# Two convolution taps in one matmul, and B and C rows made one state ahead, in the scan of a four-layer image network

## The edit

The convolution had four matmuls of 64 input rows, one for each tap. Now rows 64 to 127 of the input tile hold the same channels one pixel further, so that one matmul of 128 rows applies two taps and two matmuls do the work; the second half of the tile is filled by a second load. The two matmuls stand one state apart (at states 0 and 1, where all four stood at state 1). The C rows get two PSUM banks in place of one. TensorE issues the B and C matmuls of state n+1 before it adds up state n, and those of the next unit's state 0 before it adds up the last state and projects. The product dt x by x of the next unit moves from the end of softplus to the wait for the projection.

```diff
@@ -346,9 +347,9 @@
 
 
 
-    wx = s.sb("wx", [PAIR, P])
-    conv_row = s.sb("conv_row", [PAIR, D_CONV, P])
-    wconv = s.sb("wconv", [PAIR, D_CONV, P])
+    wx = s.sb("wx", [2 * PAIR, P])
+    conv_row = s.sb("conv_row", [2 * PAIR, TAP_PAIRS, P])
+    wconv = s.sb("wconv", [2 * PAIR, TAP_PAIRS, P])
...
-    xnc = s.sb("xnc", [PAIR, 2, LEFT + SCAN])
+    xnc = s.sb("xnc", [2 * PAIR, 2, LEFT + SCAN])
+    one_on = slice(PAIR, 2 * PAIR)
...
-    ps_c = s.ps("ps_c", [P, SUB, BANK])
+    ps_c = s.ps("ps_c", [P, 2, BANK])
...
@@ -419,7 +421,9 @@
                          (wdt_out, w["wdt_out"]), (wbc, w["wbc"]), (wout, w["wout"]), (pick_wide, w["pick"]),
                          (ident, w["ident"]), (col, w["col"]), (a_log, w["a_log"])):
             sp.dma_start(dst[:] if dst is not pick_wide else dst, src).then_inc(weights_loaded, 16)
-        sp.dma_start(xnc[:, 0, :], xn[bass.ds(image * C, PAIR), 0:LEFT + SCAN]).then_inc(xn_loaded[0], 16)
+        sp.dma_start(xnc[0:PAIR, 0, :], xn[bass.ds(image * C, PAIR), 0:LEFT + SCAN]).then_inc(xn_loaded[0], 16)
+        sp.dma_start(xnc[one_on, 0, 0:LEFT + SCAN - 1],
+                     xn[bass.ds(image * C, PAIR), 1:LEFT + SCAN]).then_inc(xn_loaded[0], 16)
 
         def unit(r, c, last_round):
             m = r * SCANS + c + 1
@@ -427,8 +431,10 @@
 
             sp.wait_ge(yout_ready, m)
             row = image * C + r * PAIR + (PAIR if c == SCANS - 1 else 0)
-            sp.dma_start(xnc[:, 1 - j, :],
+            sp.dma_start(xnc[0:PAIR, 1 - j, :],
                          xn[bass.ds(row, PAIR), nxt * SCAN:nxt * SCAN + LEFT + SCAN]).then_inc(xn_loaded[1 - j], 16)
+            sp.dma_start(xnc[one_on, 1 - j, 0:LEFT + SCAN - 1],
+                         xn[bass.ds(row, PAIR), nxt * SCAN + 1:nxt * SCAN + LEFT + SCAN]).then_inc(xn_loaded[1 - j], 16)
             sp.wait_ge(yout_ready, m + 1)
             sp.dma_start(ym[bass.ds(image * C + r * PAIR, PAIR), c * SCAN:(c + 1) * SCAN],
                          yout[:, j, :]).then_inc(stored[j], 16)
@@ -438,36 +444,36 @@
             sp.wait_ge(carried, STATES * (PAIRS * SCANS + 1))
             for j in range(2):
                 sp.wait_ge(stored[j], 16 * (PAIRS * SCANS // 2 + 1))
-            sp.wait_ge(xn_loaded[0], 16 * (PAIRS * SCANS // 2 + 1))
+            sp.wait_ge(xn_loaded[0], 32 * (PAIRS * SCANS // 2 + 1))
         return None, unit, end
 
     def stage_count(r, c):
 
-        return r * SCANS + c + 1, (r * (SCANS // 2) + c // 2 + 1) * 16
+        return r * SCANS + c + 1, (r * (SCANS // 2) + c // 2 + 1) * 32
 
     def tensor(pe):
         pe.wait_ge(weights_loaded, 16 * 11)
         nc.tensor.matmul(ps_stage[:, 0, 0:P], wdt_in[:, :], wdt_out[:, :], start=True, stop=True).then_inc(wdt_product, 1)
-        pe.wait_ge(weights_made, D_CONV + 1)
+        pe.wait_ge(weights_made, TAP_PAIRS + 1)
         pe.wait_ge(pick_made, 1)
 
         def conv(r, c):
             n, loaded = stage_count(r, c)
             pe.wait_ge(xn_loaded[c % 2], loaded)
             pe.wait_ge(yout_ready, n - 1 if r is not 0 or c else 1)
-            for b in range(SUB):
-                for k in range(D_CONV):
-                    last = nc.tensor.matmul(ps_stage[:, b, :], wconv[:, k, :],
-                                            xnc[:, c % 2, k + b * BANK:k + (b + 1) * BANK], start=k == 0,
-                                            stop=k == D_CONV - 1)
-            last.then_inc(conv_ready, 1)
+            nc.tensor.matmul(ps_stage[:, 0, :], wconv[:, 0, :], xnc[:, c % 2, 0:BANK], start=True, stop=False)
+
+        def conv_rest(r, c):
+            nc.tensor.matmul(ps_stage[:, 0, :], wconv[:, 1, :], xnc[:, c % 2, 2:2 + BANK], start=False,
+                             stop=True).then_inc(conv_ready, 1)
 
         def gate(r, c):
             n, _ = stage_count(r, c)
             pe.wait_ge(xc_ready, n)
             for b in range(SUB):
                 last = nc.tensor.matmul(ps_stage[:, b, :], wz[:, :],
-                                        xnc[:, c % 2, LEFT + b * BANK:LEFT + (b + 1) * BANK], start=True, stop=True)
+                                        xnc[0:PAIR, c % 2, LEFT + b * BANK:LEFT + (b + 1) * BANK], start=True,
+                                        stop=True)
             last.then_inc(z_ready, 1)
 
...
@@ -506,26 +512,40 @@
                                         start=n == 0, stop=n == STATES - 1)
             last.then_inc(summed, 1)
 
-        for part in (conv, gate, step_size, inputs, outputs):
+        def give_input(r, c, n):
+            pe.wait_ge(scanned, (r * SCANS + c) * STATES + n + 1 + DA_SLOTS - 2)
+            spread(drive[:, n % 2, :], n, 0, c % 2).then_inc(b_ready, 1)
+
+        def give_output(r, c, n):
+            if r is not 0 or c or n:
+                pe.wait_ge(read_ready, (r * SCANS + c) * STATES + n)
+            spread(ps_c[:, n % 2, :], n, 1, c % 2).then_inc(c_ready, 1)
+
+        for part in (conv, conv_rest, gate, step_size, inputs, outputs):
             part(0, 0)
+        pe.wait_ge(mid_ready, 2)
+        pe.wait_ge(low_ready, 2)
+        give_input(0, 0, 0)
+        give_output(0, 0, 0)
 
         def unit(r, c, last_round):
-            pe.wait_ge(mid_ready, (r * SCANS + c + 1) * 2)
-            pe.wait_ge(low_ready, (r * SCANS + c + 1) * 2)
-            for n in range(STATES):
-                q = (r * SCANS + c) * STATES + n + 1
-                pe.wait_ge(scanned, q + DA_SLOTS - 2)
-                spread(drive[:, n % 2, :], n, 0, c % 2).then_inc(b_ready, 1)
-                pe.wait_ge(read_ready, q)
-                spread(ps_c[:, 0, :], n, 1, c % 2).then_inc(c_ready, 1)
-                if n:
-                    add_up(r, c, n - 1)
-                for at, part in ((1, conv), (3, gate), (5, step_size), (7, inputs), (11, outputs)):
+            u = r * SCANS + c + 1
+            for n in range(STATES - 1):
+                give_input(r, c, n + 1)
+                give_output(r, c, n + 1)
+                for at, part in ((0, conv), (1, conv_rest), (3, gate), (5, step_size), (7, inputs), (11, outputs)):
                     if n == at:
                         part(r, c + 1)
+                add_up(r, c, n)
+            pe.wait_ge(mid_ready, u * 2 + 1)
+            pe.wait_ge(low_ready, u * 2 + 1)
+            give_input(r, c + 1, 0)
             add_up(r, c, STATES - 1)
-            pe.wait_ge(rest_ready, (r * SCANS + c + 2) * 2)
-            pe.wait_ge(gated_ready, r * SCANS + c + 2)
+            pe.wait_ge(mid_ready, u * 2 + 2)
+            pe.wait_ge(low_ready, u * 2 + 2)
+            give_output(r, c + 1, 0)
+            pe.wait_ge(rest_ready, u * 2 + 2)
+            pe.wait_ge(gated_ready, u + 1)
             for b in range(SUB):
                 last = nc.tensor.matmul(ps_stage[0:PAIR, b, :], wout[:, :], gated[:, b * BANK:(b + 1) * BANK],
                                         start=True, stop=True)
@@ -633,6 +653,9 @@
             chain.link(nc.vector.tensor_tensor(log[:, :], log[:, :], lost[:, :], ALU.add))
             nc.vector.scalar_tensor_tensor(out=dt[:, c % 2, :], in0=dt_raw[:, :], scalar=0.0, in1=log[:, :],
                                            op0=ALU.max, op1=ALU.add).then_inc(dt_ready, 1)
+
+        def step_times_x(r, c):
+            n, _ = stage_count(r, c)
             dve.wait_ge(dt_ready, n)
             chain.link(nc.vector.tensor_tensor(dtx[:, c % 2, :], dt[:, c % 2, :], xc[:, c % 2, :], ALU.mult))
 
@@ -687,7 +711,7 @@
                 dve.wait_ge(c_ready, q)
                 if n >= 2:
                     dve.wait_ge(summed, q - 2)
-                nc.vector.tensor_tensor(ab(read[:, i, :]), ab(state[:, i, :]), ps_c[:, :, :],
+                nc.vector.tensor_tensor(ab(read[:, i, :]), ab(state[:, i, :]), ps_c[:, i:i + 1, :],
                                         ALU.mult).then_inc(read_ready, 1)
                 for at, part in zip((9, 10, 12, 13, 15), parts):
                     if n == at:
@@ -696,9 +720,10 @@
             chain.link(nc.vector.scalar_tensor_tensor(out=ab(gated[:, :]), in0=ab(xc[:, j, :]), scalar=d_param,
                                                       in1=ps_y[:, :, :], op0=ALU.mult, op1=ALU.add))
             nc.vector.tensor_tensor(gated[:, :], gated[:, :], zs[:, j, :], ALU.mult).then_inc(gated_ready, 1)
+            step_times_x(r, c + 1)
             dve.wait_ge(projected, m)
             dve.wait_ge(stored[j], (r * (SCANS // 2) + c // 2 + 1) * 16)
-            nc.vector.scalar_tensor_tensor(out=ab(yout[:, j, :]), in0=ab(xnc[:, j, LEFT:]), scalar=skip[0:PAIR],
+            nc.vector.scalar_tensor_tensor(out=ab(yout[:, j, :]), in0=ab(xnc[0:PAIR, j, LEFT:]), scalar=skip[0:PAIR],
                                            in1=ps_stage[0:PAIR, :, :], op0=ALU.mult,
                                            op1=ALU.add).then_inc(yout_ready, 1)
@@ -730,8 +755,9 @@
             for n in range(STATES):
                 pick[part * STATE_ROWS + q * STATES + n, n, q * D_INNER:(q + 1) * D_INNER] = 1
     return {
```

(11 more changed lines are left out.)

## The computation

```python
xc_t = jax.lax.conv_general_dilated(xc_t, conv_w, window_strides=(1,), padding=[(D_CONV - 1, 0)], feature_group_count=D_INNER, ...)  # D_CONV = 4
xc = jax.nn.silu((xc_t + conv_b[None, :, None]).transpose(0, 2, 1))
x_dbl = xc @ x_proj_w.T
dt, Bc, Cc = jnp.split(x_dbl, [DT_RANK, DT_RANK + D_STATE], axis=-1)     # D_STATE = 16
dt = jax.nn.softplus(dt @ dt_proj_w.T + dt_proj_b)

def step(h, inp):
    dt_t, B_t, C_t, x_t = inp
    h = h * jnp.exp(dt_t[:, :, None] * A) + (dt_t * x_t)[:, :, None] * B_t[:, None, :]
    y = jnp.einsum('nds,ns->nd', h, C_t)
    return (h, y)
...
y = ys.transpose(1, 0, 2) + xc * D_param
y = y * jax.nn.silu(z)
return y @ out_proj_w.T
```

## The kernel as it stood

| | before |
|---|---|
| time, median of 3 | 28742.94 us (28738.11 to 28756.23) |
| time of the profiled execution | 28713.87 us |
| its span | 28712.1 us |
| granted TensorE clock, mean over the span | 0.729 |
| busy: TensorE matmul / VectorE / ScalarE / GpSimd | 62% / 62% / 29% / 56% |

### One profiled run, no edit

The page is one execution under the profiler, slowest core; times in us unless marked ns, Lnnn a source line. Parts: engine busy times, 40 slices in busy tenths (PEclk is TensorE's granted clock), DMA queues, the critical chain, the costliest instruction groups (busy, mean ns, idle before and its releaser), DMA issues. The chain is left out here.

```text
span 28712.1 us, 236999 instructions
## 1 busy us (share of the span) xinstructions
PE 17836.2 (62%) x68628; PEld 9065.6 (32%) x68628; DVE 17696.0 (62%) x26254; ACT 8411.0 (29%) x14586; POOL 16030.7 (56%) x15712
## 2 busy tenths in 40 slices
PE   4665855554774555447745554586466665688756
PEld 1221411112341111224411112243233332588633
DVE  5775377765555777655557775555576665488745
ACT  3443233331122333211223332112222222233333
POOL 0000166677776666777766667777777776155400
PEclk7777566667666666676766676666687777799988
DMA  1000111111111111112111111111111112788711
GB/s 50 4 4 23 43 26 25 27 38 38 45 42 28 27 27 27 38 37 50 38 28 27 27 26 41 37 48 39 31 29 29 29 29 53 276 300 298 242 35 28
DMA packets 1154856, 1646.29 MB, mean 57 GB/s; under 512 B 390704, under 2 KB 677992, under 8 KB 1151020
## 3 DMA queue, kind: packets, MB, share of 16 engines
q0 software_dynamic: 631296, 1081.56, 15.0%
q1 hardware_dynamic: 446636, 428.42, 5.0%
q10 hardware_dynamic: 76032, 125.86, 1.1%
HBM read 1339.59 MB, written 295.10 MB: 57 GB/s over the span
## 5 line engine op out<-in xcount | busy, mean ns | idle before, releaser
L1084 POOL DMA_INDIRECT both_sample_quads<-table,both_sample_index x11664 | 11907.7, 1021 | 5017.9 <-issue 4791.9
L1084 POOL DMA_INDIRECT last_quads<-table,last_index x2880 | 2935.4, 1019 | 902.0 <-issue 877.8
L1161 PE MATMUL both_sample_ps_dense<-both_sample_parts,both_sample_hot 128*128 128x400 bf16 x12960 | 2638.5, 343 | 248.1 <-DVE both_sample_quads L1382 248.1
L1161 PE MATMUL last_ps_dense<-last_parts,last_hot 128*128 128x400 bf16 x10368 | 2087.4, 340 | 186.1 <-DVE last_quads L1382 186.1
L505 PE MATMUL both_scan_ps_y<-both_scan_read,both_scan_ident 128*128 128x512 f32 x3072 | 2126.6, 782 | 46.3 <-DVE both_scan_read L690 46.3
L1126 PE MATMUL both_sample_ps_both<-both_sample_ident,both_sample_y 128*128 128x128 f32 x192 | 66.1, 448 | 3336.2 <-DVE both_sample_y L1315 3336.2
L2060 POOL DMA_INDIRECT deform_quads<-table,deform_index x1152 | 1156.5, 1004 | 1664.1 <-issue 1083.1
L1070 POOL MEMSET both_sample_ones<- 1x128 f32 x3 | 0.6, 195 | 3457.7 <-POOLq L57 3457.7
L683 DVE TENSOR_TENSOR_SCAN both_scan_state<-both_scan_decay,both_scan_carry,both_scan_drive 128x512 f32<-128x512 f32 x1344 | 1719.7, 1280 | 270.8 <-DVE both_scan_drive L676 219.8
L497 PE MATMUL both_scan_ps_c<-both_scan_split,both_scan_pick 96*128 96x512 bf16 x1536 | 741.2, 483 | 1792.9 <-DVE both_scan_read L690 1792.3
L2206 DVE SCALAR_TENSOR_TENSOR deform_cols<-deform_quads,deform_weight,deform_cols 128x256 f32<-128x256 f32 x3456 | 1504.7, 482 | 351.6 <-ACT deform_cols L2138 306.0
(11 more groups left out here) (495 smaller groups left out, 34530.4 us busy)
## 6 DMA issues: line engine op xcount, KB each, us to landing
both_sample_quads<-table,both_sample_index POOLq DMA_INDIRECT x11664
table<-table_quads ACTq DMA_DIRECT2D x144, 512.0 KB, 3.1
table<-both_finish_room SPq DMA_DIRECT2D x108, 512.0 KB, 2.6
last_quads<-table,last_index POOLq DMA_INDIRECT x2880
deform_win<-padded SPq DMA_DIRECT2D x128, 264.0 KB, 7.0
table_win<-padded SPq DMA_DIRECT2D x144, 195.0 KB, 2.6
padded<-repad_padded SPq DMA_DIRECT2D x4, 4675.0 KB, 14.0
table<-finish_room SPq DMA_DIRECT2D x36, 512.0 KB, 2.6
```

Of the source, the lines that this page charges most:

```text
L1084: pool.indirect_dma_start(out=smp.quads[:, j, n * size:(n + 1) * size], out_offset=None, in_=table, in_offset=bass.IndirectOffsetOnAxis(ap ...
L1161: last = nc.tensor.matmul(dense.ps[u % 2][:, 0:SPOTS * GC], dense.hot[:, k % 2, c, i * P:(i + 1) * P], dense.parts[:, c, k // TRIPLE, part ...
```

## Expected

VectorE was taken to set the pace, waiting most for B rows from TensorE. About 4 us a unit gave 130 us in image 0 plus 290 us elsewhere, 420 us together: 28,320 us predicted, range 28,020 to 28,540 us.

## Measured

Change in run time: -2.1%.

The kernel with the change takes 28116.06 us, median of 4 (28112.69 to 28145.77), against 28740.53 us for the kernel before beside it: a ratio of 0.9786, 95% interval 0.9773 to 0.9798, some 624 us less. The profiled execution of the kernel after has a span of 28111.3 us and a mean granted TensorE clock of 0.741.

A forecast was written before the change was run, and what follows sets the result against it.

The forecast's parts named there:

- VectorE paces the scan and that the convolution's stall is its largest wait: Image 0's scan: VectorE sets the pace, waits most for B rows, 78.6 us in 600, nearly all one 7.4 us stall per unit.
- the stall falls from 7.4 us to about 4 us and another of 1 us, 2.4 to 3 us gained: VectorE's wait for B rows behind the convolution: halved passes, but a late second load, save only 2.4 to 3 us per unit.
- 1.2 us was taken for both: Start of a unit: issues 1.2 us apart, so the second load lands about 6 us after the unit's start.
- the other stall: The second VectorE stall forecast in each unit once the convolution's two matmuls stand a state apart, near 1 us.
- the stalls by the other preparations shrink by 0.5 us: VectorE's stalls in each unit from preparations other than the convolution: estimated to shrink by 0.5 us.
- the moved product hides 0.7 us a unit: The product dt x by x, moved to the wait for the projection: hides 0.7 us per unit.
- the gathers take back a quarter: Images 1 to 3: the tile after only two units in eight waits for gathers, leaving 96 x 4 x 0.75 = 290 us.
- The sum: Whole kernel: about 4 us a unit, 130 us in image 0 and 290 us in the others, together 420 us.

## Review

### Why the prediction was right, and which of its terms were not

**The main cause.** Halving the convolution's passes (recorded matmuls, two for each fp32 matmul) made the kernel faster. Alone, with B and C made as before, it took 526 of the some 624 us (28232.5 us). The finished kernel with four taps from one load, two at each of the states 0 and 1, took 481 us more than with two (28597.2 us). The passes stood in TensorE's program between two B matmuls, 7.19 us long, and VectorE, which sets the pace of the scan, stood still for 7.40 us in the unit read and 7.1 us in the mean of image 0, of 66 us for a unit. With four passes and nothing else changed they took 3.41 us, the stall 3.10 us. The rest of the gain is the moved product: put back it cost 140 us.

B and C a state ahead, the part that looks largest in the diff, gave nothing measurable on top of the two-tap convolution as it is built, with the convolution's two matmuls split over states 0 and 1 (ratios 0.9819 without it and 0.9834 with it, the product unmoved in both). Alone, with four taps at state 1, it was worth 235 us. What it gives with two taps that are not split was not run; the splitting begins the convolution a state earlier, ahead of its second load, and to move the two matmuls one state back made the finished kernel 63 us faster (28053.44 us). The worths do not add up: alone they make 526, 235 and 140 us, together 624. That they take from the same waits fits this, and was not shown part by part.

The Trainium skill, page "TensorEngine Tiling (Array Packing)", "The Problem", says that a contraction of 64 rows or fewer leaves the array underused. This trace agrees: with the other 64 rows filled by a second tap, not by the tiling that the page goes on to, the same convolution took 3.41 us where it took 7.19.

**That VectorE paces the scan and that the convolution's stall is its largest wait: right.** Over image 0's 32 units its wait for B rows fell from 278.7 to 94.2 us and its scan from 2085 to 1901 us. The forecast called the convolution's stalls nearly all of that wait; they were some 226 of the 278.7 us.

**That the stall falls from 7.4 us to about 4 us and another of 1 us, 2.4 to 3 us gained: too little.** One stall of 3.15 us was left in the unit read, 2.8 us a unit in the mean, so some 4.3 us were gained. The picture was right: the first matmul stood 4.80 us waiting for the second load. Two sizes were off. First, the two loads are issued 0.66 us apart and the first follows the store by 0.71 us, where 1.2 us was taken for both. The 1.2 us was read in a unit that opens a round of the loop; the next unit of the kernel before has 0.71 us:

```profile
1076.71 0.52 SPq L433 DMA_DIRECT2D ym<-first_yout  x1
1077.42 0.50 SPq L430 DMA_DIRECT2D first_xnc<-xn  x1
```

So the second load was in 4.5 us after the unit's first product, 5.1 us after the output before it began, and not about 6. Second, the other stall did not come: TensorE's granted clock was 0.50 of full speed, its lower level, from 1018.0 to 1023.8 us, and 1.00, its upper one, from 1025.0 us, after it had worked without a gap through the first convolution matmul, the adding-up and the B and C rows; and two passes of adding-up took 1.02 us there where they took 1.91 a state earlier. With the two matmuls one state later, when both loads are in, the wait for B rows is 2.8 us in the whole image, so what was left of it was the second load.

**That the stalls by the other preparations shrink by 0.5 us: too little.** They were 1.65 us a unit over image 0 and became 0.2, some 1.5 us gained. B and C made ahead do this: with that alone and four taps, 52 us of waits for B rows went out of image 0, 1.6 us a unit, and the convolution's stall stayed at 6.9 us.

**That the moved product hides 0.7 us a unit: too little.** Putting it back cost 140 us in 128 units, 1.1 us each. The product itself takes 0.69 us; of the 41 us in image 0, 20 were the wait for the projection, 12 small rises of other waits, and where the rest comes from was not found.

**Not foreseen: a new wait.** The carry is the last column of a state, which ScalarE copies for the scan of the next stretch. VectorE's wait for it rose from 4.0 to 29.1 us in image 0 and from 10.7 to 86.0 us in images 1 to 3. ScalarE works in its written order and stands at the silu of the convolution (6.62 us in the unit read), which waits for the second load, while the next carry is behind it. That is where the order's gain went in image 0: added, with the splitting, to the two-tap convolution with the product unmoved, it took 27 us of waits for B rows out of image 0 (125.2 to 98.5) and put 30 us of waits for the carry in (4.0 to 34.2). With the convolution one state later the trade is plainer still: 91 us of waits for B rows gone, 77 us of waits for the carry come. Moving the silu behind one more decay and carry took 45 us of that away and brought the time to 27984.29 us; but in image 0 25 us came back as waits for B rows and 20 us as waits for the projection, and its scan became only 3.5 us shorter.

The Trainium skill, page "ScalarE: Activation LUTs", "What ACT_TABLE_LOAD costs", gives about 1283 ns for a table load and a drain of about 1380 ns beside it. With the convolution one state later, the load behind the silu took 1.28 us and the next decay began 0.02 us after its end: these rows show no drain, and the measurement decides.

**That the gathers take back a quarter: right in size, in its way only for half.** In images 1 to 3 VectorE's wait for gathers rose by 126 us while their stretches became 413 us shorter, so 126 of some 540 us, 23%, were taken back: 4.3 us a unit gained there, 5.8 us in image 0, where no gathers run. The forecast put this in the tiles that stand between the units. There the wait rose by 66 us (221 to 286); the other 60 us are in the tiles behind the scan (1080 to 1141 us), which the forecast did not name. Why they wait longer was not followed, so that the share came out is in part luck.

**The sum.** 4 us a unit were forecast, 130 us in image 0 and 290 us in the others, 420 us in all; it was 5.8 us, 184 and 413 us, 597 of the 601 us between the two profiled executions, and 624 us by the medians. The 5.8 us in image 0 are by the waits: B rows 5.8 less, where 2.9 to 3.5 were forecast with the other preparations; projection 0.3 less, the carry 0.8 more; some 0.4 us less are not accounted for by these waits. The time fell within the forecast range, nearer its low end than the forecast itself, mostly for the waits for B rows. The new wait for the carry, put at nothing, pulled the other way and hid part of that miss.

### What to carry to other kernels

Where one engine paces and another serves it from a written order, look for the longest piece of work between two services and shorten it: a contraction that fills half the rows is the first candidate, and here it paid more than the reordering around it. Before reordering ahead, follow each engine that waits for the moved work: an engine that stands in order at one wait holds back what it should have given next, and much of the stall only changes its name. Small independent products belong into the waits that the chain cannot lose, as the one at the projection.

### What the hardware showed that was not expected

- Four passes fewer gave more than their own time. With the two-tap convolution alone the convolution took 3.8 us less and the stall was 4.3 us shorter in the units read, and image 0 gained 4.6 us a unit. In those units the B matmul behind it ran in 0.38 us, at a granted clock of 1.00, after four passes; before, after eight, it took 0.61 us at 0.50. The granted clock of 500 to 2300 us was 0.75 before and 0.78 with the two-tap convolution alone, with less TensorE work in it (busy 1166 us of 1800 against 1221), and 0.80 in the kernel after. With four taps and B and C ahead it was 0.73, with the taps split over two states besides (and the product moved) 0.72. Why the clock rose with less work was not tried.
- The time of a load's landing was nearly the same for one and for two behind each other, 2.7 and 2.8 us in image 0.
